# Retrieval in row groups of 32 and 64 rows with states summed by VectorE; projection with the sine product first and values stored by four tiles

**Trace summary.** How to read it: one execution, slowest core, us unless ns; L and a number is a source line. 1 busy time by engine, 2 the same in 40 slices (tenths; PEclk the granted TensorE clock), 3 DMA queues, 4 the chain that set the end, 5 groups by cost and what they waited for, 6 DMA issues and landing times. The chain is left out here.

```text
span 4862.5 us, 85026 instructions
## 1 busy us (share of the span) xinstructions
PE 4279.9 (88%) x25520; PEld 2839.0 (58%) x25520; DVE 3078.6 (63%) x5688; ACT 1774.1 (36%) x3497; POOL 1318.2 (27%) x1350
## 2 busy tenths in 40 slices
PE   7758998999788888699999899978888888699998
PEld 3434444444355555489988778854444444377776
DVE  5658777778354434244444466657777777588887
ACT  4436777778533324265411144420000000133333
POOL 3431222222113113100000022222222222277776
PEclk9988999899789999799999999999999999899999
DMA  5674444444112222223177544432222222111111
GB/s 182 216 201 81 88 81 83 85 88 88 63 75 86 91 86 78 81 81 106 54 248 235 166 137 142 144 108 64 65 63 61 61 61 62 40 55 53 52 56 50
DMA packets 399759, 475.94 MB, mean 98 GB/s; under 512 B 92289, under 2 KB 302977, under 8 KB 398530
## 3 DMA queue, kind: packets, MB, share of 16 engines
q1 hardware_dynamic: 397378, 464.88, 33.9%
q0 software_dynamic: 2176, 8.39, 0.5%
HBM read 269.66 MB, written 201.88 MB: 97 GB/s over the span
## 5 line engine op out<-in xcount | busy, mean ns | idle before, releaser
L705 ACT ACTIVATE at_pt<-at_st 128x512 f32<-128x512 f32 x1152 | 625.3, 596 | 229.4 <-PE at_st L620 214.9
L742 DVE TENSOR_REDUCE at_parts<-at_sm 128x8 f32<-128x1024 f32 x320 | 390.5, 1220 | 165.9 <-PE at_sm L603 109.3
L1852 POOL TENSOR_TENSOR rt_qx<-rt_qkT,rt_hm 128x1024 f32<-128x1024 f32 x128 | 241.2, 1906 | 670.8 <-PE rt_p_a L1875 609.5
L572 POOL TENSOR_SCALAR_AFFINE_SELECT at_pt<-at_pt 128x256 f32<-128x256 f32 x512 | 198.9, 406 | 733.4 <-ACT at_pt L705 733.4
L620 PE MATMUL at_st<-at_qs,at_ks 64*128 64x512 f32 (+3 forms) x1536 | 296.9, 424 | 76.8 <-ACT at_pt L705 53.2
L620 PEld LDWEIGHTS at_st<-at_qs,at_ks 64*128 64x128 f32 x1536 | 135.8, 192 | 385.5 <-ACT at_pt L705 332.6
L1883 PE MATMUL rt_p_r<-rt_st,rt_qkT 128*128 (+3 forms) x640 | 277.1, 531 | 68.2 <-DVE rt_acc L1993 65.8
L740 DVE TENSOR_REDUCE at_parts<-at_sm 128x2 f32<-128x1024 f32 x256 | 312.5, 1221 | 32.9 <-PE at_sm L596 29.2
L637 PE MATMUL at_o<-at_pt,at_vs 128*32 128x512 f32 (+3 forms) x3072 | 332.5, 521 | 0.7 <-ACT at_nmt L694 0.4
L1993 DVE SCALAR_TENSOR_TENSOR rt_acc<-rt_p_r,rt_gt,rt_acc 128x128 f32<-128x128 f32 x896 | 305.2, 349 | 26.1 <-issue 1.3
L596 PE MATMUL at_sm<-at_ks,at_qs 48*128 48x128 f32 (+3 forms) x2304 | 279.4, 331 | 42.0 <-DMA at_ks<-s_qk_parts 27.9
(11 more groups left out here) (233 smaller groups left out, 8734.4 us busy)
## 6 DMA issues: line engine op xcount, KB each, us to landing
s_qk_parts<-pr_part_t SPq DMA_DIRECT2D x64, 512.0 KB, 4.5
s_ec_t<-di_ect SPq DMA_DIRECT2D x64, 512.0 KB, 2.6
mx_ect<-s_ec_t SPq DMA_DIRECT2D x64, 512.0 KB, 3.6
at_qs<-s_qk_parts SPq DMA_DIRECT2D x192, 128.0 KB, 4.3
at_ks<-s_qk_parts SPq DMA_DIRECT2D x192, 128.0 KB, 6.6
s_o_t<-at_ot SPq DMA_DIRECT2D x64, 256.0 KB, 2.7
mx_ot<-s_o_t SPq DMA_DIRECT2D x64, 256.0 KB, 3.8
s_v<-pm_vp SPq DMA_DIRECT2D x64, 256.0 KB, 2.2
```

The source lines that it names most:

```text
L705: ac.activation(pt[n % NP][:, par], st[(2 * n + par) % 3][:, :], ACT.Exp, scale=DH ** -0.5) \
L742: ve.tensor_reduce(to[:, :, at:at + 3 * step_of + 1:step_of], sm[m % 2][:, :, :].rearrange("p a (x n) -> p a x n", n=P), AX.X, ALU.max).th ...
L1852: ins = gp.tensor_tensor(qx[:, i % 2, 8 * c:8 * c + 8], qkT[:, i % 4, c].unsqueeze(1).broadcast_to((P, 8, P)), hm[:, :].unsqueeze(2).broad ...
```

**Starting point.**

- time, median of 3 runs: 4848.84 us (4844.3 to 4869.51)
- time of the profiled execution: 4864.43 us
- its span: 4862.5 us
- TensorE busy: 4279.9 us (88%)
- VectorE busy: 3078.6 us (63%)
- ScalarE busy: 1774.1 us (36%)
- GpSimd busy: 1318.2 us (27%)
- granted TensorE clock, mean: 0.947 of full speed

**Task.**

```python
# projection of layer 0 (16 heads of 16), x normalised before
q = (x @ Wq.T).reshape(B, S, H, Dh); k = ...; v = ...
q, k = q * cos + rotate_half(q) * sin, k * cos + rotate_half(k) * sin

# retrieval of layer 1, segments of 64 rows (N = 16 a sequence), pq, pk = elu(.) + 1
S_chunk = einsum('bnchk,bnchv->bnhkv', pkc, vc)
S_cum = cumsum(S_chunk, axis=1);  S_excl = S_cum - S_chunk
inter = einsum('bnchk,bnhkv->bnchv', pqc, S_excl)
A = einsum('bnchk,bndhk->bnhcd', pqc, pkc) * tri
intra = einsum('bnhcd,bndhv->bnchv', A, vc)
denom = einsum('bnchk,bnchk->bnch', pqc, z) + EPS
x_out = x + ((inter + intra) / denom[..., None]).reshape(B, T, D) @ Wo.T
h_retrieved = einsum('btn,bthk,bnhkv->bthv', gates_cached, pq, S_cum).reshape(B, T, D)
return gate_current * x_out + h_retrieved
```

**Change tried.** In the projection GpSimd issues the sine product of the tile five back before the roots of the tile one back, and the values are kept for four tiles and stored by one DMA, with the parts.

In retrieval the scores come from eight matmuls over 32 rows each (256 columns), after a GpSimd product that spreads queries by odd and even heads only; ScalarE copies them from PSUM and GpSimd masks them in place. The states of a tile are made by matmuls over 64 rows without accumulation, and VectorE adds each to the state before it, in four steps a state by head modulo four. States are read by matmuls over 64 rows, and one VectorE operation of 256 columns accumulates a gated read where two of 128 did. The state before a tile enters the result behind the turned values and not in the value matmuls. GpSimd begins the accumulator with the gated input, so that the end is one VectorE operation. Scores, state sums, projection, values and their turns share four PSUM banks (`p_g`), the reads have the other four. The loop body holds two sequences. Lines of `retrieve` that the diff removes stand in the kernel above; here are the new ones.

```diff
-        vt = ph.sb("vt", [P, 4, D])
+        vt = ph.sb("vt", [P, 2, G, QT, G * DH])
...
-                sp.wait_ge(*v_copied(t + 1))
-                sp.dma_start(v_c[b, :, :, i].rearrange("g p n -> p g n"),
-                             vt[:, u].rearrange("p (g n) -> p g n", g=G)).then_inc(stored[u].sem, 16)
             def store_parts(t, b, i):
                 if i % QT != QT - 1:
                     return
+                v = i // QT
+                sp.wait_ge(*v_copied(t + 1))
                 sp.wait_ge(*lo_done(t + 1))
                 sp.sem_inc(passed, 1)
-                v = i // QT
+                sp.dma_start(v_c[b, :, :, v * QT:v * QT + QT].rearrange("g p i n -> p g i n"),
+                             vt[:, v]).then_inc(parts_stored[v].sem, 16)
...
-            staggered(gp, ALL, [(1, roots), (5, times_sin)], R)
+            staggered(gp, ALL, [(5, times_sin), (1, roots)], R)
...
-                ac.wait_ge(*stored[i % 4](quarter(b, i)))
-                ac.activation(vt[:, i % 4], pv[u][:, 0:D], ACT.Copy).then_inc(v_copied.sem, 1)
+                ac.wait_ge(*parts_stored[i // QT](b))
+                ac.activation(vt[:, i // QT, :, i % QT, :], pv[u][:, 0:D].rearrange("p (g n) -> p g n", g=G), ACT.Copy) \
+                    .then_inc(v_copied.sem, 1)
...
+RB = 4
+PAIR = 2 * TILES
+STATES = [2 * (i % TILES) + 1 for i in range(PAIR)]
+FILLS = [-(-n // RB) for n in STATES]
+LINKS_BEFORE = [sum(STATES[:i]) for i in range(PAIR + 1)]
+FILLS_BEFORE = [sum(FILLS[:i]) for i in range(PAIR + 1)]
+FILL_ENDS = [LINKS_BEFORE[i] + min(RB * f + RB, STATES[i]) for i in range(PAIR) for f in range(FILLS[i])]
...
+        of2 = ph.sb("of2", [P, 2])
+        of4 = ph.sb("of4", [P, 4])
+        of8 = ph.sb("of8", [P, 8])
...
+        pk = ph.sb("pk", [P, 4, D])
+        qx = ph.sb("qx", [P, 2, 2, 2, P])
+        asb = ph.sb("asb", [P, 2, 2, 8, P])
+        last = ph.sb("last", [P, 4, 2, 8, ONE])
+        acc = ph.sb("acc", [P, 4, D])
...
+        p_r = ph.ps("p_r", [P, 2, 2, 2, RB * SEG])
+        p_g = ph.ps("p_g", [P, 4, 4 * P])
+        p_a = p_g[:, :, :].rearrange("p r (c m t) -> p r c m t", c=2, m=2)
+        p_s = p_g[:, 0:2, 0:2 * 8 * ONE].rearrange("p s (c h d) -> p s c h d", c=2, d=ONE)
+        p_w = p_g[:, 0, 0:D]
+        p_o = p_g[:, 2].rearrange("p (g t) -> p g t", t=P)
+        p_t = p_g[:, 2, 0:D].rearrange("p (c t) -> p c t", t=P)
+        p_on = p_g[:, 3].rearrange("p (h d) -> p h d", d=VP)
...
+        slot = lambda i, n: i // TILES * (2 * TILES) + n
+        links = lambda k, i, n: acc_link(k * LINKS_BEFORE[PAIR] + LINKS_BEFORE[i] + n)
+        fill = lambda k, i, f: k * FILLS_BEFORE[PAIR] + FILLS_BEFORE[i] + f
+        bank_pair = lambda i, f: (FILLS_BEFORE[i] + f) % 2
+        later = lambda k, i: k * (PAIR - 2) + i - i // TILES
+        def emptied(k, i, f):
+            x = FILLS_BEFORE[i] + f - 2
+            return acc_link(k * LINKS_BEFORE[PAIR] + FILL_ENDS[x] - (LINKS_BEFORE[PAIR] if x < 0 else 0))
...
+            zero = gp.to_reg(0.0)
+            def spread(t, k, i):
+                gp.wait_ge(*loaded[i % 4](quarter(k, i) + 1))
+                gp.wait_ge(*a_made(t - 1))
+                for m in range(2):
+                    ins = gp.tensor_tensor(qx[:, i % 2, :, m], qkT[:, i % 4, 0:2],
+                                           of2[:, m:m + 1].unsqueeze(2).broadcast_to((P, 2, P)), ALU.mult)
+                ins.then_inc(q_spread.sem, 1)
+            def mask(t, k, i, q):
+                gp.wait_ge(*a_copied(2 * t + q + 1))
+                gp.sem_inc(passed, 1)
+                for c in range(2):
+                    a = asb[:, i % 2, c, 4 * q:4 * q + 4]
+                    ins = gp.affine_select(a, a, [[0, 4], [1, P]], ALU.is_ge, zero, base=0, channel_multiplier=-1)
+                if q:
+                    ins.then_inc(a_masked.sem, 1)
+            def begin(t, k, i):
+                gp.wait_ge(*s_done(t - 3))
+                gp.tensor_tensor(acc[:, i % 4].rearrange("p (r c x) -> p r c x", r=2, c=2),
+                                 xn[:, i % 4].rearrange("p (c r x) -> p r c x", r=2, c=2),
+                                 gt[:, i % 4, 0:1].unsqueeze(2).unsqueeze(3).broadcast_to((P, 2, 2, SEG)),
+                                 ALU.mult).then_inc(acc_begun.sem, 1)
+            def spread_last(t, k, i):
+                gp.wait_ge(*s_kept(8 * t))
+                gp.wait_ge(*o_turned(t - 3))
+                gp.tensor_tensor(last[:, i % 4], st[:, slot(i, STATES[i] - 2)],
+                                 of8[:, :].unsqueeze(1).unsqueeze(3).broadcast_to((P, 2, 8, ONE)), ALU.mult) \
+                    .then_inc(last_made.sem, 1)
             def body(k, i):
+                newer, new = behind(k, i, 0), behind(k, i, 1)
+                if newer:
+                    spread(*newer)
+                if new:
+                    mask(*new, 0)
+                    mask(*new, 1)
+                if newer:
+                    begin(*newer)
+                    if newer[2] % TILES:
+                        spread_last(*newer)
+            rounds_of(gp, body, 1)
         @block.tensor
         def _(pe):
+            pe.wait_ge(const_in, 5 * 16)
+            def products(t, k, i):
+                pe.wait_ge(*q_spread(t + 1))
+                pe.wait_ge(*s_done(t - 2))
+                pe.wait_ge(*s_kept(8 * t + 8))
+                pe.wait_ge(*o_copied(t - 1))
+                pe.wait_ge(*on_done(t - 1))
                 for c in range(2):
+                    for r in range(4):
+                        rows = slice(32 * r, 32 * r + 32)
+                        mm = pe.matmul(p_a[:, r, c], qkT[rows, i % 4, 2 + c], qx[rows, i % 2, c], start=True, stop=True)
+                mm.then_inc(a_made.sem, 1)
+            def add_states(t, k, i):
+                pe.wait_ge(*loaded[i % 4](quarter(k, i) + 1))
+                pe.wait_ge(*a_copied(2 * t - 1))
+                for c in range(2):
+                    for seg in range(2):
+                        rows = slice(seg * SEG, seg * SEG + SEG)
+                        mm = pe.matmul(p_s[:, seg, c], pk[rows, i % 4, c * P:c * P + P],
+                                       vp[rows, i % 4, 8 * c:8 * c + 8, 0:ONE], start=True, stop=True)
                 mm.then_inc(s_made.sem, 1)
+            def read_states(t, k, i, f):
+                n0, n1 = RB * f, min(RB * f + RB, STATES[i])
+                if f == 0:
+                    pe.wait_ge(*s_kept(8 * t + 8))
+                pe.wait_ge(*emptied(k, i, f))
+                for c in range(2):
+                    for r in range(2):
+                        rows = slice(SEG * r, SEG * r + SEG)
+                        mm = pe.matmul(p_r[:, bank_pair(i, f), r, c, 0:(n1 - n0) * SEG], qkT[rows, i % 4, c],
+                                       st[rows, slot(i, n0):slot(i, n1), c, 4 * r:4 * r + 4, 0:DH], start=True, stop=True)
+                mm.then_inc(r_made.sem, 1)
+            def values(t, k, i):
+                pe.wait_ge(*a_masked(t + 1))
+                for g in (0, 2, 1, 3):
+                    for h in range(4):
+                        mm = pe.matmul(p_o[h * VP:h * VP + VP, g], vp[:, i % 4, 4 * g + h],
+                                       asb[:, i % 2, g // 2, 4 * (g % 2) + h], start=True, stop=True,
+                                       skip_group_check=True)
+                mm.then_inc(o_made.sem, 1)
+            def turn_values(t, k, i):
+                pe.wait_ge(*o_copied(t + 1))
+                pe.wait_ge(*on_done(t))
+                if i % TILES:
+                    pe.wait_ge(*last_made(later(k, i)))
                 for g in range(4):
+                    mm = pe.matmul(p_on[:, 4 * g:4 * g + 4].rearrange("p h d -> p (h d)"), oT[:, g], ident[:, :],
+                                   start=g == 0, stop=True, is_transpose=True, skip_group_check=True)
+                if i % TILES:
+                    for c in range(2):
+                        mm = pe.matmul(p_on[:, 8 * c:8 * c + 8, 0:ONE], qkT[:, i % 4, c], last[:, i % 4, c],
+                                       start=False, stop=True, skip_group_check=True)
+                mm.then_inc(o_turned.sem, 1)
+            def turn_on(t, k, i):
+                pe.wait_ge(*on_done(t + 1))
+                for c in range(2):
+                    mm = pe.transpose(p_t[:, c], on[:, 8 * c:8 * c + 8].rearrange("p h d -> p (h d)"), ident[:, :])
+                mm.then_inc(on_turned.sem, 1)
+            def project(t, k, i):
+                pe.wait_ge(*on_copied(t + 1))
+                pe.wait_ge(*s_done(t))
+                for c in range(2):
+                    mm = pe.matmul(p_w, onT[:, c], wo[:, c], start=c == 0, stop=c == 1)
+                mm.then_inc(projected.sem, 1)
             def body(k, i):
+                newer, new, old, done = (behind(k, i, lag) for lag in range(4))
+                fills = FILLS[old[2]] if old else 0
+                if new:
+                    products(*new)
```

(138 more changed lines are left out.)

152 lines of the change are left out of this document (16 added, 136 removed).

**After the run.** Change in run time: -4.6%.

The changed kernel takes 4633.76 us in the median of 4 runs (4619.67 to 4640.59) against 4857.08 us in the median of 4 runs of the kernel before (4844.3 to 4869.51), timed together: ratio 0.9542, 95% interval 0.9521 to 0.9563, 223.3 us less. The profiled execution has a span of 4629.0 us, where before it was 4862.5 us.

A forecast was written before the change was run, and what follows sets the result against it. Retrieval was taken to be bound by the chain of a round across engines, saving 120 us, and the projection by TensorE's own work, saving 30: 4849 - 120 - 30 = 4700 us, between 4600 and 4810.

The forecast's parts named there:

- both mechanisms: Retrieval's shorter round, minus 120 us, and the projection's sine product taken first, minus 30 us.
- matmuls in row groups overlap: Retrieval: in groups of 32 rows four matmuls may overlap; products 1.2 us a tile instead of 4.1, state reads about half.
- the estimate of 1.2 us a tile: Retrieval: score products on TensorE in groups of 32 rows, 1.2 us a tile instead of 4.1.
- VectorE's relief: Retrieval: VectorE loses masks (2.7 us a tile) and half of 16 accumulations, gains wider ones and eight state sums.
- The chain through the shared banks: Retrieval: four shared PSUM banks make a round a chain of 12.5 us, mean 13.2 against 15.1, minus 120 us.
- an ordinary round: Retrieval: products, copies, turn and state matmuls, state sums, projection, turn of values and division, 12.5 us in all.
- eight state sums: Retrieval: VectorE's state sums of about 0.3 us each, 2.4 us in a row, where it had about 1.3 us.
- the two copies of the scores: Retrieval: two ScalarE copies in the chain of a round, 2.2 us (twice 0.60 us and some more).
- the sums with their hand-overs: Retrieval: state sums with hand-overs in the chain of a round, 3.2 us.
- the 15 forecast: Retrieval: in the last tiles of a sequence VectorE's accumulations stretch the round to about 15 us.
- VectorE's wait of 1.49 us a tile for GpSimd's sine product: Projection: the rotation sum waits for GpSimd; taking the sine product first frees up to 1.49 us.
- TensorE's own work: Projection: about 4.0 of a 4.75 us period, limiting the gain to about 0.45 us in 64 tiles, minus 30 us.
- a round of 16.5 us: Retrieval: shared banks chain the round harder, 90 us more; 4910 us with the projection's gain spoiled by a third; slower 0.10.

**Why the prediction was right, and what it mis-sized.**

Forecast were 4700 us, between 4600 and 4810, with both stages faster; measured were 4633.76 us. The direction and both mechanisms held, and the gain of 223 us was larger than the forecast's 150. Both stages gained more than forecast: retrieval 166 us instead of 120, the projection 64 instead of 30. That the time stayed inside the range owes something to luck: a wait for loads that the forecast did not have was worth 57 us, and with the loads made one round earlier the kernel took 4576.4 us, below the range.

- **Main cause, as forecast: in retrieval, matmuls in row groups overlap and take TensorE's work off the round.** A row group is 32 or 64 of the 128 rows over which a matmul sums. Between first and last output TensorE was busy for 835 us of 941 before and for 555 of 775 after; the score matmuls alone went from 260.9 us of stage to 77.1, where the estimate of 1.2 us a tile said 77, and the state reads from 277 to 165 us. With the scores made over all 128 rows again, and GpSimd's longer spread for them, for which TensorE did not wait, the kernel took 4728.0 us, 94 us more than the changed one: this one part is a good half of retrieval's gain of 166 us. The scores themselves took about 175 us more there; most of the rest was hidden because TensorE's wait for a tile's loads went from 79.6 us to 0.5. With all scores on rows 0 to 31 and all reads on rows 0 to 63, a kernel that leaves out the other heads' part, a single run took 4963.9 us, but there the granted clock of the stage was 0.69 as well, so that this size is no clean price. At a granted clock of 1.00 in both kernels, the same 16 score instructions took 3.69 us there and 1.15 in the changed kernel. How much the reads in groups of 64 rows carry by themselves was not run. The Trainium skill, page "TensorEngine Tiling (Array Packing)", section Key Properties, says that different tiles can execute weight loads and matmuls in parallel; this trace agrees, with 1008 score instructions of 420 ns in 77.1 us and their 1008 weight loads of 195 ns in 51.4 us.

- **VectorE's relief, a smaller part that no run isolates.** The masks and narrow accumulations left VectorE (705 to 424 us busy in the stage). With the masks put back on VectorE, and ScalarE's copies and GpSimd's masks gone, the kernel took 4688.2 us: VectorE was busy for 143 us more and the kernel was 54 us slower. In the same run the masks stood where the copies had been between the scores and the next use of their banks, and the step behind them waited 88 us instead of 46, so that a part of the 54 us is this longer hand-over. The wider accumulations (348 us busy before, 247 after) were not put back. These two parts do not add up to a proof of the 166 us, since their effects hide behind one another in a round.

- **The chain through the shared banks: right in kind, too long in size.** The prediction added up 12.5 us for an ordinary round and 13.2 us in the mean, for 120 us of gain. The mean of the 63 intervals is 12.2 us (770.0 over 63), and that holds the unforeseen wait below; most rounds lie between 11 and 13 us. In one round, eight state sums take 1.65 us where 2.4 were counted, and the two copies of the scores 1.94 where 2.2 were; from the start of the state matmuls to the start of the projection it is 2.68 us, where the sums with their hand-overs alone were put at 3.2. The 15.1 us a tile of the old kernel, from which the gain was taken, come from a window of 970 us that begins 30 us before the first output; between outputs it was 14.9 us. Rounds of a tile with many states do take longer: the longest in one sequence were 15.6 and 14.3 us, against the 15 forecast. The same page of the Trainium skill, section PSUM Bottleneck, says that tiling speeds up TensorE but not the evacuation of PSUM; here the two copies of a tile's scores take 1.94 us both behind scores of 1.15 us in row groups and behind scores of 3.95 us over all rows, so the traces agree.

- **A wait that the sum did not have.** The round now uses a tile's loads one step earlier, in the state matmuls and the spread of the queries, while the loads into the four buffers still start only when the tile four back is done. TensorE waited 79.6 us for them. With eight buffers and the loads one round earlier the kernel took 4576.4 us, 57 us less than the changed kernel, at a granted clock of 0.92 in the stage instead of 0.87. So the chain was over-counted by more than its total shows, and this wait made up a part. It is also where some of TensorE's saved 280 us went: 114 us of them came back as idle time, of which this is the largest piece.

- **The clock, not foreseen.** TensorE was granted 0.87 of full speed in the stage instead of 0.99, that is, more stretches at the lower of its two levels (1.2 and 2.4 GHz). The same four projection instructions took 1.13 us in one round, at a granted clock of 1.00, and 2.07 us in the next, at 0.50; their mean rose from 416 to 501 ns. No run isolates what this costs or what brought it about; a rough estimate, from 555 us busy scaled by 0.87 over 0.99, is 67 us of TensorE's time, of which a part would hide behind other waits.

- **Projection: the mis-sized step was TensorE's own work.** VectorE's wait of 1.49 us a tile for GpSimd's sine product went as forecast once GpSimd made that product first, but the prediction let TensorE stop the gain at "about 4.0 of a 4.75 us period", for 0.45 us a tile and 30 us. That 4.0 is the sum of four rows of one tile's timeline (0.44, 1.88, 1.03 and 0.65 us), and such rows overlap: one starts while the last instructions of the row before it are still open. The window printed below, from the kernel before, has TensorE busy for 168.6 of 220 us, which at 4.71 us a tile is 3.6 us; with the order changed alone a tile takes 3.60 us, 1.1 us less than before. There TensorE is busy for 200 of 210 us over 58 tiles, 3.45 us each, and VectorE for 196 us, so that either may hold the stage. The order alone gave 66 us (4789.0 us against 4855.0), and the store of the values by four tiles alone gave nothing (4850.6 us, ratio 0.9989, 0.9975 to 1.0002). With both the stage took 232.9 us, 6 us more than with the order alone.

```profile
30.00:250.00 220.00, 168.57 (x642) 93.12 (x640) 141.11 (x411) 101.05 (x275) 88.15 (x92) 1.00 0.67 213
```

The way in which the kernel could have become slower, a round of 16.5 us, did not come about: the mean round is 12.2 us. (Its 4910 us keep the projection's full 30 us; with a third of them spoiled, as the sentence says, the sum is 4919.) That banks are shared costs waits, but fewer than the row groups saved.

**What to carry to other kernels.**

When the contraction splits into groups of 32 or 64 rows, matmuls that stand on different row groups and write different PSUM banks, as here, overlap; the time saved is then limited by the chain of copies, loads and sums between them, so look next at which hand-over TensorE waits for (here the loads, one round of lead worth 57 us). In an in-order queue put the operation whose input is already there ahead of the one that waits for the newest tile: swapping two steps of GpSimd's round gave 66 us. And take an engine's own work per tile from its busy time over many tiles, not by adding up rows of the timeline, which overlap.

**What the runs showed of the hardware that was not expected.**

A busy TensorE does not keep its clock by that alone. In the kernel before it was busy for 835 of 941 us of retrieval and was granted 0.99. With all scores on rows 0 to 31 and all reads on rows 0 to 63 it was busy for 1035 of 1088 us and was granted 0.69, in a single run; with scores over all rows it was busy for 674 of 860 us and was granted 0.93. What makes the difference was not tested.

VectorE and GpSimd slow each other where both work from SBUF. In the projection with the sine product first, GpSimd's product lengthened from 1265 to 1537 ns in the mean and VectorE's normalisation from 415 to 728 ns, while VectorE's cosine product, which reads PSUM, stayed at 683 ns (684 before). The timeline of that kernel shows three meetings:

```profile
201.75 0.68 DVE L341 TENSOR_TENSOR pr_roped<-pr_ra,pr_rb 128x512 f32<-128x512 f32 x1
201.97 1.60 POOL L230 TENSOR_TENSOR pr_rb<-pr_qk_sw,pr_sin 128x512 f32<-128x512 f32 x1
...
202.35 0.68 DVE L333 TENSOR_TENSOR pr_ra<-pr_pqk,pr_cos 128x512 f32<-128x512 f32 x1
...
202.95 0.77 DVE L323 TENSOR_SCALAR pr_xn<-pr_xt,pr_mv,pr_rs 128x256 f32<-128x256 f32 x1
...
205.50 1.27 POOL L230 TENSOR_TENSOR pr_rb<-pr_qk_sw,pr_sin 128x512 f32<-128x512 f32 x1
205.67 1.64 DVE L341 TENSOR_TENSOR pr_roped<-pr_ra,pr_rb 128x512 f32<-128x512 f32 x1
```

The product started while the rotation sum ran and took 1.60 us; the normalisation started while the product ran and took 0.77, ending 0.15 us behind it. One tile later the product started first and took 1.27 us, and the rotation sum behind it took 1.64 instead of 0.68. Each time the one that started later became longer; the rotation sum and the product kept their 0.68 and 1.27 us where they were first. The cosine product, which ran wholly beside the 1.60 us product, took its usual 0.68. In retrieval the final sum of the kernel before, with its inputs in SBUF, took 483 to 1860 ns; the new one reads one input from PSUM and takes 473 to 486 ns. In one round it started 0.30 us before the end of a GpSimd product of 0.62 us, and took 0.48. The Trainium skill, page "SBUF — State Buffer", section "Who interferes with whom", says that only the port pair that VectorE and GpSimd share causes contention and that it is an exclusive lock; the three meetings agree with that.
